# Casts of a dense product shared out by unit size, and a one-hot product's weights read from PSUM

**Trace summary.** One profiled execution on the slowest core, in us unless ns is written; L12 is line 12 of the kernel. 1 busy time (PEld: TensorE's weight loads), 2 busy tenths in 40 slices (PEclk: granted clock), 3 DMA queues, 4 the chain that ended last, 5 costly groups with the idle time before them and its releaser, 6 DMA issues.

```text
span 2099.7 us, 27420 instructions
## 1 busy us (share of the span) xinstructions
PE 1395.7 (66%) x9615; PEld 1095.6 (52%) x9615; DVE 1054.1 (50%) x2116; ACT 718.6 (34%) x1202; POOL 1050.8 (50%) x1044
## 2 busy tenths in 40 slices
PE   0246676565666676766666664568888787887877
PEld 0134564454555555555555533356666575665656
DVE  6554454445345556544545454334444354455555
ACT  4122333333233333333233444323333343343334
POOL 5755244444443544444345556247777505676760
PEclk9986687777787888887888867779999898899899
DMA  7436233343243444343333444546555455655554
GB/s 229 98 93 172 62 114 102 101 128 104 81 116 100 122 121 119 104 115 87 99 105 96 133 126 141 143 122 168 155 158 158 134 157 139 169 147 156 157 146 110
DMA packets 320510, 266.98 MB, mean 127 GB/s; under 512 B 32330, under 2 KB 297957, under 8 KB 320373
## 3 DMA queue, kind: packets, MB, share of 16 engines
q1 hardware_dynamic: 272708, 189.44, 30.8%
q0 software_dynamic: 33552, 69.34, 13.4%
q10 hardware_dynamic: 14112, 6.43, 1.1%
HBM read 212.08 MB, written 53.00 MB: 126 GB/s over the span
## 4 chain that ended last, share of the span: by engine, by line
PE 48%; another core or an unknown queue 21%; issue 14%; DVE 11%; ACT 5%; DMA 1%; SPq 0%; ACTq 0%; DVEq 0%
PE pc L1419 18%; PE ps L1275 6%; PE pc L1235 4%; PE ps L877 4%; PE ps L968 3%; ACT Cb L1247 2%; DVE Jt L1209 2%; PE pc L1233 2%; PE ps L1493 1%; DVE Rt L1198 1%; PE pc L1231 1%; PE pc L1232 1%; PE pc L1614 1%; PE ps L1149 1%
## 5 line engine op out<-in xcount | busy, mean ns | idle before, releaser
L852 POOL DMA_INDIRECT Dt<-h_d,idx x624 | 611.8, 980 | 673.6 <-PE ps L877 484.3
L1458 POOL DMA_INDIRECT Dg<-g_d,idx x390 | 412.7, 1058 | 300.8 <-issue 109.4
L1419 PE MATMUL pc<-Kt,hi 128*128 128x512 f32 (+1 forms) x980 | 411.9, 423 | 22.8 <-issue 17.9
L1419 PE MATMUL pc<-Kt,lo 128*128 128x512 f32 (+1 forms) x980 | 394.2, 405 | 1.6 <-issue 1.5
L1247 ACT ACTIVATE Cb<-pc 128x784 uint8<-128x784 f32 x304 | 243.8, 823 | 269.4 <-remote 150.1
L1235 PE MATMUL pc<-Jt,Rt 128*128 128x196 bf16 x1216 | 175.6, 281 | 202.5 <-ACT Cb L1247 92.6
L1352 DVE CAST Kt<-Ut 128x2048 fp32r<-128x2048 uint8 (+3 forms) x168 | 234.5, 1401 | 70.6 <-PE pc L1419 45.3
L1235 PEld LDWEIGHTS pc<-Jt,Rt 128*128 128x128 bf16 x1216 | 113.6, 108 | 257.7 <-issue 231.4
L1419 PEld LDWEIGHTS pc<-Kt,hi 128*128 128x128 f32 x980 | 200.3, 204 | 70.1 <-issue 30.4
L1419 PEld LDWEIGHTS pc<-Kt,lo 128*128 128x128 f32 x980 | 199.4, 204 | 37.4 <-issue 1.9
L1209 DVE TENSOR_TENSOR Jt<-ps,keyT 128x1568 bf16<-128x1568 bf16 x204 | 196.7, 969 | 42.3 <-remote 25.0
(11 more groups left out here) (155 smaller groups left out, 1650.0 us busy)
## 6 DMA issues: line engine op xcount, KB each, us to landing
Ut<-c_d SPq DMA_DIRECT2D x126, 448.0 KB
Dt<-in_ea SPq DMA_DIRECT2D x208, 192.0 KB
c_d<-Cb SPq DMA_DIRECT2D x38, 784.0 KB
Dq<-in_ea SPq DMA_DIRECT2D x77, 192.0 KB
Dt<-h_d,idx POOLq DMA_INDIRECT x624
g_d<-ht ACTq DMA_DIRECT2D x98, 64.0 KB
r_d<-rt SPq DMA_DIRECT2D x98, 64.0 KB
sp<-g_d SPq DMA_DIRECT2D x14, 448.0 KB
```

The costliest lines, as they stand in the source:

```text
L852: e.indirect_dma_start(Dt[:, s, t, 0:128], None, h_d, bass.IndirectOffsetOnAxis(idx[:, c:c + 1], 0))\
L1419: last = e.matmul(pc[:, k % 2, 0:n], part[:, q, :], Kt[:, t % NK, j - q0, 0:n], start=(x == 0 and t % 2 == 0 and j == 0 and part is hi), s ...
L1458: e.indirect_dma_start(Dg[:, s, t, :], None, (g1_d, g2_d)[L], bass.IndirectOffsetOnAxis(idx[:, c:c + 1], 0)).then_inc(s_gg[s], 16)
```

**Old kernel.**

| | before |
|---|---|
| median of three runs | 2,116.65 us |
| profiled execution, its own time | 2,102.01 us |
| its span | 2,099.7 us |
| TensorE / VectorE / ACT / GpSimd busy | 66% / 50% / 34% / 50% of the span |
| mean granted TensorE clock | 0.832 |
| GpSimd gathers in the dense stage | 390, median 944 ns, mean 1,058 ns |

**Computes.**

```python
def reference(x, src, dst, edge_attr_128, edge_weight, W_msg, W_self, W1_l, b1_l, W1_r, W2_l, b2_l, W2_r):
    h = maximum(layernorm(x), 0)
    # layer 0: weighted messages
    msg = (h @ W_i)[dst] + (h @ W_j)[src] + edge_attr_128 @ W_e
    x = x + segment_sum(edge_weight[:, None] * msg, dst) + h @ W_self
    # layer 1: two mean convolutions
    h = maximum(layernorm(x), 0)
    h = relu(mean(h[src], by=dst) @ W1_l.T + b1_l + h @ W1_r.T)
    h = mean(h[src], by=dst) @ W2_l.T + b2_l + h @ W2_r.T
    return x + log_softmax(h)
```

**Patch.** Casts go by the unit's parity: even units (four source rows) to ACT, odd ones (three) to VectorE, in place of two in five to ACT. In `hot`, every fourth oct of a weighted block copies that block's weights from `wp` in SBUF to a strip of the PSUM bank `ps3`, and the three products read them from there. `give_r` of the second convolution moves from bank `ps3` to `ps2`.

```diff
         ip = ps[3][:, :].bitcast(BF16)[:, 0:196]
+        wpp = ps[3][:, :].bitcast(BF16)[:, 512:704].rearrange("p (a w two) -> p a w two", w=32, two=2)
...
         def give_r(L, b):
             m = turn_of[L, b]
-            o = (0, 3)[L]
+            o = (0, 2)[L]
...
                     own = R[:, 8 * (i % 2):8 * (i % 2) + 8, :]
+                    if m % 4 == 0:
+                        pair = wp[:, :, 8 * m:8 * m + 32, :].rearrange("p a w two -> p a (w two)").bitcast(F32)
+                        link(e, e.tensor_copy(ps[3][:, 256:352].rearrange("p (a w) -> p a w", w=32), pair))
                     for part, to in ((1, RW[:, m % 2, 0, :, :]), (2, RW[:, m % 2, 1, :, :]), (0, own)):
-                        e.tensor_tensor(pairs(to), pairs(own), each(wp[:, part, 8 * m:8 * m + 8, :], 64), ALU.mult)
+                        e.tensor_tensor(pairs(to), pairs(own), each(wpp[:, part, 8 * (m % 4):8 * (m % 4) + 8, :], 64), ALU.mult)
...
-        unit_by = ["act" if t % 5 in (1, 3) else "dve" for t in range(4 * NI)]
+        unit_by = [("act", "dve")[t % 2] for t in range(4 * NI)]
```

**After the run.** The kernel now needs 3.2% more time.

The change makes the kernel slower: 2,182.4 us in the median (2,162.97 to 2,194.07, ten runs) against 2,112.44 us (2,099.65 to 2,132.69, ten runs) of the kernel before. The ratio is 1.0321, 95% interval 1.0274 to 1.0367, or about 68 us. Ratios are taken over executions in the faster of the chip's two states, run beside each other, so they differ by up to 0.6% from the quotient of the medians printed. The profiled execution took 2,173.53 us, its span 2,171.6 us.

A forecast was written before the change was run, and what follows sets the result against it. The prediction saw a chain of waits alternating between TensorE, ACT and VectorE in the counting stage, then TensorE first on the chain in the dense stage. Its terms summed to about 8 us less: 2,108 us, 8 times in 10 between 2,082 and 2,135.

The forecast's parts named there:

- neither cast bounds the stage: Dense stage: TensorE's weight loads waited only 3.4 us for VectorE casts, 0.7 for ACT; a unit pair keeps TensorE 3.3 us.
- the new sums of the casts: Dense stage: VectorE's casts go from 222 to about 220 us, ACT's from 172 to 240 us, 68 us more.
- the longer ACT queue: Dense stage: it may delay the small copies that TensorE waits for, plus 0 to 10 us.
- The strongest way to slower: Dense stage: in-order ACT holds casts for a free buffer, copies behind them; about 2,145 us; slower by over 1%: 0.16.
- faster gathers bring 5 to 20 us: Dense stage: GpSimd's gathers save 44 us, but it also waits for TensorE, so perhaps 5 to 20 us reach the end.
- The sum: Whole kernel: all terms together give about 8 us less.
- VectorE's gain: Counting stage: 156 products with weights from PSUM save at most 9 us of VectorE time; 13 copies give back about half.

**Why the prediction was wrong.**

The prediction was 2,108 us, a time within 1% of before being the likeliest, with a range of 2,082 to 2,135. Measured were 2,182.4 us, 3.2% slower.

**The main cause.** The change gives every four-row cast to ACT. VectorE's four-row casts (1.22 us) had held up GpSimd's gathers; its three-row casts (1.75 us) don't. Freed of them, the dense stage's gathers took 957 ns in the mean in place of 1,058 and followed each other every 1.26 us in place of 1.40, and TensorE and all that hangs on it lost time: the dense stage grew from 741 to 794 us. The share-out of the casts alone costs 2.85%, 61 us. With a 0.12 us memset and a wait on GpSimd after each gather of the dense stage, and nothing else altered, the same share-out costs 0.07% (interval -0.4 to +0.5%). With half of the units on ACT but half of the four-row casts left on VectorE the kernel is 0.5% slower than before.

**Step by step.**

- That neither cast bounds the stage, and the new sums of the casts (240 us on ACT, 220 on VectorE), were right: 239.7 and 219.4 were measured. Weight loads waited 13.8 us for casts, up from 4.1.
- That the longer ACT queue costs 0 to 10 us wasn't contradicted by any run. ACT's casts cut in pieces under the old share-out kept it busy for 226 us in place of 182 and cost 0.6%, 13 us; the full 255 us with paced gathers cost 0.07%. The strongest way to slower, that ACT's casts hold its small copies back, named the right side and the wrong cause: with ACT's casts moved one unit later in its list the loss stayed (3.15%).
- The step that failed is the last: that faster gathers bring 5 to 20 us. The first half of it held, 40 us of GpSimd time were saved (412.7 to 373.1) where 44 were forecast. But GpSimd had already been waiting for TensorE, 65.7 us, so a quicker GpSimd had little to give, and the forecast took it to be at worst useless. It wasn't: GpSimd's wait for TensorE rose to 167.9 us. The sign of the term was wrong: in place of a gain of 5 to 20 us stands the 61 us that the share-out alone costs, the larger part of the result.
- The sum gave 8 us less; the middles of its terms (some 5 more, 4 less and 13 less) give about 12 less, or 8 if VectorE's gain reaches the end nowhere.
- The weights in PSUM were put down as a gain of a few us on VectorE. The product's time didn't move (688 to 682 ns), the copies cost nothing (ratio 1.0017 with the copies made and not read), but reading them from PSUM costs 1.27%, 27 us, in the counting stage. Here too a hold-up of the gathers disappears, a small one of some 8 us in all. That this is the cause was only argued. With the whole change and the gathers of both stages paced, the kernel took 2,071.4 us, 1.2% less than before, which fits but doesn't prove it: the counting stage came out shorter than before the change, so pacing has a gain of its own there.

The parts add up to 88 us where the whole change costs 68; no run says why.

**Which casts hold the gathers.** In the trace the four-row cast took VectorE 1.22 us for 2,048 elements, the three-row cast 1.75 us for 1,536. By the Trainium skill, VectorE: DVE Perf Modes, section "Mode 2×_2P", an operation with a single source, both sides in SBUF, uses both read ports if the outermost dimensions of source and destination are even, or odd and equal. The trace agrees: the fast cast reads 4 rows and writes one run of 2,048, the slow one reads 3 and writes one run of 1,536. By the Trainium skill, SBUF — State Buffer, section "Who interferes with whom", VectorE in such a mode and GpSimd share a pair of ports, and whichever issues first blocks the other for its whole instruction. The trace of the kernel before agrees: the 82 gathers that began during a three-row cast took 0.94 us in the median, the 26 that began during a four-row cast 1.68 us, and 40 of the 44 us by which the dense stage's gathers exceed 0.95 us each fall on gathers beside four-row casts. One of each:

```profile
1603.07 1.75 DVE L1352 CAST Kt<-Ut 128x1536 fp32r<-128x1536 uint8 x1 [1.71 <-PE pc L1419]
...
1603.38 0.94 POOL L1458 DMA_INDIRECT Dg<-g_d,idx  x1 [0.30 <-issue]
...
1608.02 1.23 DVE L1352 CAST Kt<-Ut 128x2048 fp32r<-128x2048 uint8 x1 [3.19 <-remote]
...
1608.37 1.69 POOL L1458 DMA_INDIRECT Dg<-g_d,idx  x1 [0.30 <-issue]
```

The prediction put the long gathers down to these casts, rightly, and then took the hold-up for a loss alone.

**What stays open.** Why gathers every 1.25 us cost TensorE what gathers every 1.33 us don't: the traces show pauses of TensorE, VectorE and ACT together, the longest some 10 us, in which only GpSimd works, but not what the three then wait for. These pauses go with the runs of gathers (gathers that start at most 4 us apart). In the kernel after, all 18 of over 5 us (behind the first 110 us) began within a run, and 12 of them ended within 2.8 us after a run's last gather, a place that makes up a tenth of the time. They aren't waits for other transfers: in the pause from 1,417 us on, no queue but that of the gathers moved a packet from 1,418 to 1,427 us, the gathers' packets filled a fifth of the DMA engines' time, and VectorE went on 1.2 us after the last gather's end. They aren't the whole loss either: pauses over 2 us add up in the dense stage to 42 us before, 58 after, 72 with the share-out alone and 38 with it and pacing. TensorE's busy time there rose from 596 to 611 us as its granted clock fell from 0.90 to 0.88, which is another 15 of the 53 us.

The pacing was never run beside the old share-out. It may have a gain of its own in the dense stage too, as in the counting stage, which would then hide a loss that doesn't come by the gathers; against that, the paced dense stage (752 and 753 us) isn't shorter than that before (741), and the mixed order, without any memset, is nearly free as well. The pacing also makes GpSimd wait for its own memset after every gather, and no run tells that wait from the wider spacing; the mixed order (half of the four-row casts on VectorE, 1,035 ns a gather, a mean distance of 1.37 us, 0.5% slower) speaks for the spacing. More spacing isn't always better: with all four-row casts on VectorE the gathers took 1,119 ns, TensorE began to wait for their data, and the kernel was 1.15% slower than before.

**What to carry to other kernels.**

An engine with slack isn't free to be made faster: ask what it will do more closely packed, and what it shares that with. When a change of share-out moves the time, rival theories on load and on queue order can be run alone, with the load added under the old order and the order moved under the new load; read from the engine's busy time how much of the load arrived (here 44 of 72 us). A small delay on the side engine is a cheap test of whether its pace matters, and here the kernel with both it and the change was 1.2% faster than before, where the change alone was 3.2% slower.

**What the runs showed of the hardware.**

- With a 0.12 us memset and its wait after each of GpSimd's gathers the dense stage took 753 us in place of 813 (one profiled execution of each, on two chips), and the ratio to the kernel before fell from 1.0285 to 1.0007.
- TensorE, VectorE and ACT at times stood still together for up to 10 us while GpSimd's gathers ran on. Pauses over 2 us, after the first 110 us, add up to 214 us in the trace before and 236 us in the trace after, and to 155 us with both stages paced. In the counting stage they are 207 us with the weights alone in PSUM, 188 us in the kernel with the share-out alone, whose counting stage is the old one, and 118 us with both stages paced (each is a stretch between the end of the last and the start of the next instruction of the three engines).
- VectorE products with both inputs in SBUF also held gathers up. In the timeline of the kernel before, the gather that began in a pair of them took 1.41 us for 0.94:

```profile
704.93 1.29 DVE L1206 TENSOR_TENSOR RW<-Rt,wp 128x1024 bf16<-128x1024 bf16 x2
705.03 1.41 POOL L852 DMA_INDIRECT Dt<-h_d,idx  x1 [0.30 <-issue]
```

  What gathers beside such products took over 0.95 us adds up to 8.8 us for 57 of them before, and to 0.9 us for 55 of them with the weights alone in PSUM. Of the gathers with nothing else of VectorE beside them, 9 of 17 took 1.13 to 1.41 us before, the others 0.94 us; with the weights in PSUM all 17 took 0.94 to 0.95 us.
